# Three attention layers on one core: score operands stacked in 64 rows per head instead of 128

**Trace summary.** How to read it: one execution, slowest core, us unless ns; L and a number is a source line. 1 busy time by engine, 2 the same in 40 slices (tenths; PEclk the granted TensorE clock), 3 DMA queues, 4 the chain that set the end, 5 groups by cost and what they waited for, 6 DMA issues and landing times.

```text
span 529.1 us, 13604 instructions
## 1 busy us (share of the span) xinstructions
PE 433.9 (82%) x4921; PEld 296.0 (56%) x4921; DVE 377.0 (71%) x971; ACT 290.0 (55%) x659; POOL 172.4 (33%) x331
## 2 busy tenths in 40 slices
PE   5367989998998888888888886525499998999996
PEld 3145656665665656666656664311266665766653
DVE  3366788777786798898898884376367776877842
ACT  2104756766665647656665565320166665766773
POOL 8702364223332454564555456210101010010100
PEclk9988999999999999999999999755669999999998
DMA  3584335442453334553455421502113231323100
GB/s 104 157 170 115 68 91 123 105 115 61 96 124 93 67 91 99 127 140 98 105 135 128 93 62 35 120 0 64 34 39 65 48 76 37 78 45 77 38 24 13
DMA packets 56278, 44.41 MB, mean 84 GB/s; under 512 B 10018, under 2 KB 53396, under 8 KB 53908
## 3 DMA queue, kind: packets, MB, share of 16 engines
q1 hardware_dynamic: 56212, 43.54, 35.7%
HBM read 22.96 MB, written 20.55 MB: 82 GB/s over the span
## 4 chain that ended last, share of the span: by engine, by line
PE 42%; DMA 19%; issue 12%; DVE 11%; POOL 8%; ACT 5%; SPq 3%; ACTq 0%; POOLq 0%; DVEq 0%
PE ps_v L612 9%; DMA stk<-part_scr 8%; PE ps_b L547 8%; PE ps_a L566 7%; POOL pr L1099 6%; DMA stk<-cls_scr 5%; DMA max_scr<-mt 4%; DVE nm L896 3%; PE bench L667 2%; PE bench L700 2%; ACT pr L838 2%; PE bench L668 2%; PE bench L639 1%; SPq L459 1%; PE ps_a L580 1%
## 5 line engine op out<-in xcount | busy, mean ns | idle before, releaser
L896 DVE TENSOR_REDUCE nm<-ps_a 128x2 f32<-128x512 f32 (+2 forms) x368 | 222.2, 637 | 59.5 <-PE ps_a L566 58.4
L838 ACT ACTIVATE pr<-ps_b 128x384 f32<-128x384 f32 (+1 forms) x384 | 196.2, 528 | 79.3 <-PE ps_b L547 75.9
L566 PE MATMUL ps_a<-stk 96*128 96x256 bf16 (+2 forms) x768 | 135.0, 267 | 8.1 <-DMA stk<-cls_scr 8.0
L547 PE MATMUL ps_b<-stk 99*128 99x256 bf16 (+2 forms) x768 | 134.8, 259 | 4.8 <-ACT pr L838 4.4
L612 PE MATMUL ps_v<-pr,vv 128*32 128x256 f32 (+2 forms) x1536 | 89.5, 351 | 8.6 <-POOL pr L1099 7.9
L566 PEld LDWEIGHTS ps_a<-stk 96*128 96x128 bf16 x768 | 73.7, 102 | 34.3 <-DMA stk<-cls_scr 12.1
L1099 POOL TENSOR_SCALAR_AFFINE_SELECT pr<-pr 128x256 f32<-128x256 f32 (+1 forms) x128 | 65.0, 538 | 50.0 <-ACT pr L838 49.9
L547 PEld LDWEIGHTS ps_b<-stk 99*128 99x128 bf16 x768 | 64.1, 99 | 26.5 <-ACT pr L838 11.7
L612 PEld LDWEIGHTS ps_v<-pr,vv 128*32 128x32 f32 x1536 | 41.5, 110 | 37.7 <-POOL pr L1099 11.5
L1093 POOL TENSOR_SCALAR_AFFINE_SELECT pr<-pr 128x1024 f32<-128x1024 f32 x32 | 35.1, 1098 | 83.8 <-ACT pr L838 83.8
L777 ACT ACTIVATE mt<-bench 48x128 bf16<-48x128 bf16 (+1 forms) x48 | 12.9, 269 | 65.0 <-PE bench L639 64.9
(11 more groups left out here) (141 smaller groups left out, 537.6 us busy)
## 6 DMA issues: line engine op xcount, KB each, us to landing
stk<-part_scr SPq DMA_DIRECT2D x48, 384.0 KB
part_scr<-parts SPq DMA_DIRECT2D x48, 192.0 KB, 3.1
part_scr<-parts SPq DMA_DIRECT2D x48, 128.0 KB, 2.4
part_scr<-parts SPq DMA_DIRECT2D x48, 64.0 KB, 2.0
stk<-max_scr SPq DMA_DIRECT2D x96, 6.0 KB
out_dram<-xr SPq DMA_DIRECT2D x8, 128.0 KB, 3.7
xr<-in_x_dram SPq DMA_DIRECT2D x1, 896.0 KB, 5.7
max_scr<-mt SPq DMA_DIRECT2D x32, 12.0 KB
```

What stands on the lines that cost most here:

```text
L547: last = pe.matmul(ps_b[:, i % 2, at:at + b - a], stk[0:KB, buf, h, 1, t * P:(t + 1) * P], stk[0:KB, buf, h, 0, a:b], start=True, stop=True)
L566: return pe.matmul(dst, stk[0:KA, buf, h, 0, t * P:(t + 1) * P], stk[0:KA, buf, h, 1, a:b], start=start, stop=True, skip_group_check=True)
L838: act.activation(pr[:, i % RING, 0:wd], ps_b[:, i % 2, 0:wd], ACT.Exp, scale=SCALE).then_inc(exp_done, 1)
L896: dve.tensor_reduce(dst, src, AX.X, ALU.max, negate=True).then_inc(max_taken, 1)
```

**Starting point.**

| what | value |
|---|---|
| median of 3 runs | 529.95 us (527.9 to 530.71) |
| span of the profiled execution, beside that time | 529.1 us |
| TensorE matmul busy | 433.9 us (82%) |
| TensorE weight load busy, overlaps the matmuls | 296.0 us (56%) |
| VectorE busy | 377.0 us (71%) |
| ScalarE busy | 290.0 us (55%) |
| GpSimd busy | 172.4 us (33%) |
| first-pass matmuls (L566), 768 | 135.0 us |
| second-pass matmuls (L547), 768 | 134.8 us |
| row maxima on VectorE (L896), 368 | 222.2 us |
| transfers of the queue that fills `stk` and others, share of 16 engines | 35.7% |

**Reference program.**

```python
def reference(x, ctx, ...):
    x = x + attn(layernorm(x))         # scores = q k / sqrt(8), causal, softmax, v, projection
    x = x + xattn(layernorm(x), ctx)   # |i - j| <= 64
    x = x + classes(layernorm(x))
    return x

def classes(x):                        # REG = 5
    q, k, v = split(x @ W_qkv)
    sim = cosine(q_g, q[:, REG:]).mean over heads, scaled to 0..1
    pos = sim > 0.9
    x_pos, x_neg = masked_attn(pos), masked_attn(~pos)      # the register tokens are in both
    reg_out = (x_pos[:, :REG] + x_neg[:, :REG]) * 0.5
    tok_out = where(pos, x_pos[:, REG:], x_neg[:, REG:])
    return concatenate([reg_out, tok_out]) @ W_proj + b_proj
```

**Change tried.** A head's stack now takes one half of the partitions: heads 0 to 3 of a group (quad r = 0) lie in partitions 0 to 52, heads 4 to 7 (r = 1) in 64 to 116. The first pass takes the quads in the order 1, 0 while the second pass takes them in the order 0, 1. Loads of the stack, the class rows and the maxima are issued per half; the register queries come by transfers from DRAM and are laid out so that one matmul over all rows serves a head of each quad. The numbers of score buffers (3 and 2) are unchanged.

```diff
-    MROW = 96
+    G = 64
+    QD = HH // 2
+    MROW = CLS + 2
     KA = MROW
     KB = MROW + 3
+    NA, NB = 3, 2
...
         if k == CLASS:
-            return [("full", i) for i in range(HH)] + [("reg", 0)]
...
+        for r in (1, 0):
+            h = QD * r
+            if k == SELF:
+                c += [("tile0", h), ("tile1", h), ("tile1", h + 2)]
+            if k == CROSS:
+                c += [("window", h + j) for j in range(QD)]
+            if k == CLASS:
+                c += [("full", h + j) for j in range(QD)] + [("reg", h)]
...
-        stk = sb("stk", [P, 2, NH, 2, S], BF16)
-        qx = sb("qx", [P, 2, NH, 32], BF16)
+        stk = sb("stk", [P, 2, 2, QD, 2, S], BF16)
+        qx = sb("qx", [P, 2, 2, QD, 2, 32], BF16)
...
-                sp.dma_start(stk[0:CLS, buf, h0:h0 + HH],
-                             part_scr[u].rearrange("t (d h) s q -> (t d) h s q", d=HD)[:, h0:h0 + HH]
-                             ).then_inc(stack_sem(g), 16)
+                for r in range(2):
+                    sp.dma_start(stk[G * r:G * r + CLS, buf, g % 2],
+                                 part_scr[u].rearrange("t (d h) s q -> (t d) h s q", d=HD)[:, h0 + QD * r:h0 + QD * (r + 1)]
+                                 ).then_inc(stack_sem(g), 16)
+                    if kind(u) == CLASS:
+                        sp.dma_start(qx[G * r:G * r + CLS, buf, g % 2, :, r, 0:REG],
+                                     part_scr[u].rearrange("t (d h) s q -> (t d) h s q", d=HD)[
+                                         :, h0 + QD * r:h0 + QD * (r + 1), 0, 0:REG]).then_inc(stack_sem(g), 16)
...
-                    c = c.unsqueeze(1).broadcast_to([2, HH, S])
-                    sp.dma_start(stk[CLS:CLS + 2, buf, h0:h0 + HH, s, :], c).then_inc(stack_sem(g), 16)
+                    c = c.unsqueeze(1).broadcast_to([2, QD, S])
+                    for r in range(2):
+                        sp.dma_start(stk[G * r + CLS:G * r + CLS + 2, buf, g % 2, :, s, :], c).then_inc(stack_sem(g), 16)
...
-                for t in range(NT):
-                    sp.dma_start(stk[MROW:MROW + 3, buf, h0:h0 + HH, 0, P * t:P * (t + 1)],
-                                 m[:, HH * t:HH * (t + 1)]).then_inc(max_ready[g % 2], 16)
-                if kind(u) == CLASS:
-                    c = m[:, NT * HH:].rearrange("k a c -> k (a c)").rearrange("k (h r) -> k h r", h=HH)
-                    sp.dma_start(qx[MROW:MROW + 3, buf, h0:h0 + HH, :], c).then_inc(max_ready[g % 2], 16)
+                for r in range(2):
+                    at = G * r + MROW
+                    sp.dma_start(stk[at:at + 3, buf, g % 2, :, 0, :],
+                                 m[:, NT * QD * r:NT * QD * (r + 1)].rearrange("k (j t) q -> k j (t q)", t=NT)
+                                 ).then_inc(max_ready[g % 2], 16)
+                    if kind(u) == CLASS:
+                        sp.dma_start(qx[at:at + 3, buf, g % 2, :, r, :],
+                                     m[:, NT * HH + r].rearrange("k (j c) -> k j c", j=QD)
+                                     ).then_inc(max_ready[g % 2], 16)
...
-                    last = pe.matmul(ps_b[:, i % 2, at:at + b - a], stk[0:KB, buf, h, 1, t * P:(t + 1) * P],
-                                     stk[0:KB, buf, h, 0, a:b], start=True, stop=True)
+                    last = pe.matmul(ps_b[:, i % NB, at:at + b - a], stk[rows, buf, g % 2, j, 1, t * P:(t + 1) * P],
+                                     stk[rows, buf, g % 2, j, 0, a:b], start=True, stop=True)
...
-                    return pe.matmul(dst, stk[0:KA, buf, h, 0, t * P:(t + 1) * P], stk[0:KA, buf, h, 1, a:b],
+                    return pe.matmul(dst, stk[rows, buf, g % 2, h % QD, 0, t * P:(t + 1) * P],
+                                     stk[rows, buf, g % 2, h % QD, 1, a:b],
                                      start=start, stop=True, skip_group_check=True)
...
-                    for h in range(HH):
+                    for j in range(QD):
                         for t in range(NT):
-                            last = pe.matmul(bench[:, XC * i:XC * (i + 1)], stk[0:KB, buf, h0 + h, 1, P * t:P * (t + 1)],
-                                             qx[0:KB, buf, h0 + h, 0:XC], start=True, stop=True)
+                            last = pe.matmul(bench[:, 2 * XC * i:2 * XC * (i + 1)],
+                                             stk[:, buf, g % 2, j, 1, P * t:P * (t + 1)],
+                                             qx[:, buf, g % 2, j, :, 0:XC], start=True, stop=True)
...
-                        pool.tensor_copy(qx[0:CLS, buf, h0:h0 + HH, 0:REG],
-                                         stk[0:CLS, buf, h0:h0 + HH, 0, 0:REG]).then_inc(qx_ready, 1)
```

More of the change, by code:

```diff
@@ L44, in layer_kernel @@
     NM = NT * HH + 2
+    NSMALL = 10
+    NA, NB = 3, 2
     RING = 12
@@ L191, in max_chunks @@
         k = kind(g // 2)
[L192 to L196, removed]
-            return [("full", i) for i in range(HH)] + [("reg", 0)]
-        return []
+        c = []
+        for r in (1, 0):
[6 more added lines that the diff above has]
+                c += [("full", h + j) for j in range(QD)] + [("reg", h)]
+        return c
     chunk_base = {}
@@ L252, in layer_kernel @@
         neg_half = sb("neg_half", [P, NT * NH])
-        stk = sb("stk", [P, 2, NH, 2, S], BF16)
-        qx = sb("qx", [P, 2, NH, 32], BF16)
-        qx_cls = sb("qx_cls", [1, 2, 2, NH, 32], BF16)
+        stk = sb("stk", [P, 2, 2, QD, 2, S], BF16)
+        qx = sb("qx", [P, 2, 2, QD, 2, 32], BF16)
+        qx_cls = sb("qx_cls", [1, 2, 2 * NH // 2, 32], BF16)
         pr = sb("pr", [P, RING, 2 * S])
@@ L275, in layer_kernel @@
         mt = sb("mt", [3 * NM, 2, P], BF16)
-        px = sb("px", [P, HH, NT, XC])
+        px = sb("px", [P, QD, NT, 2, XC])
         otx = sb("otx", [P, 2, XC])
@@ L295, in layer_kernel @@
         cls_t = sb("cls_t", [4 * B * NT, P], BF16)
-        ps_a = ctx.enter_context(nc.psum_tensor("ps_a", [P, 3, 512], F32))
-        ps_b = ctx.enter_context(nc.psum_tensor("ps_b", [P, 2, 512], F32))
+        ps_a = ctx.enter_context(nc.psum_tensor("ps_a", [P, NA, 512], F32))
+        ps_b = ctx.enter_context(nc.psum_tensor("ps_b", [P, NB, 512], F32))
         ps_v = ctx.enter_context(nc.psum_tensor("ps_v", [P, 2, S], F32))
@@ L325, in layer_kernel @@
         stack_ready = [sem(f"stack_ready{i}") for i in range(4)]
-        qx_ready = sem("qx_ready")
         max_scores, max_taken, max_parts = map(sem, ["max_scores", "max_taken", "max_parts"])
@@ L384, in stack_count @@
                 if live(gg // 2):
-                    total += 16 * (1 + (2 if kind(gg // 2) == CLASS else 0))
+                    total += 16 * (2 + (6 if kind(gg // 2) == CLASS else 0))
             return total
@@ L391, in max_count @@
                 if live(gg // 2):
-                    total += 16 * (NT + 1 if kind(gg // 2) == CLASS else NT)
+                    total += 16 * (4 if kind(gg // 2) == CLASS else 2)
             return total
@@ L437, in stacks @@
                     sp.wait_ge(filled, turn("reg_scores", g - 4) + 1)
-                sp.dma_start(stk[0:CLS, buf, h0:h0 + HH],
-                             part_scr[u].rearrange("t (d h) s q -> (t d) h s q", d=HD)[:, h0:h0 + HH]
-                             ).then_inc(stack_sem(g), 16)
+                for r in range(2):
[6 more added lines that the diff above has]
+                                         :, h0 + QD * r:h0 + QD * (r + 1), 0, 0:REG]).then_inc(stack_sem(g), 16)
             def class_rows(g):
-                u, h0, buf = g // 2, HH * (g % 2), (g // 2) % 2
+                u, buf = g // 2, (g // 2) % 2
                 sp.wait_ge(cls_stored, 16)
@@ L500, in _ @@
                     for k in range(2):
-                        sp.dma_start(qx[CLS + k:CLS + k + 1], qx_cls[0:1, k]).then_inc(small_in, 16)
+                        for r in range(2):
+                            at = G * r + CLS + k
+                            sp.dma_start(qx[at:at + 1].rearrange("p b a j s c -> p (b a j) s c")[:, :, r, :],
+                                         qx_cls[0:1, k]).then_inc(small_in, 16)
                 if live((g + 1) // 2):
@@ L537, in second_pass @@
             def second_pass(g, c):
-                u, buf, h = g // 2, (g // 2) % 2, HH * (g % 2) + c
+                u, buf, r, j = g // 2, (g // 2) % 2, c // QD, c % QD
                 i = HH * half_no[g] + c
+                rows = slice(G * r, G * r + KB)
                 if c == 0:
                     pe.wait_ge(max_ready[g % 2], max_count(g))
-                if i >= 2:
-                    pe.wait_ge(exp_done, i - 1)
+                if i >= NB:
+                    pe.wait_ge(exp_done, i - NB + 1)
                 at = 0
                 for t, a, b in SPANS[kind(u)]:
-                    last = pe.matmul(ps_b[:, i % 2, at:at + b - a], stk[0:KB, buf, h, 1, t * P:(t + 1) * P],
-                                     stk[0:KB, buf, h, 0, a:b], start=True, stop=True)
```

(74 more changed lines are left out.)

**Outcome.** The edit cost 10.2% of the run time.

The changed kernel takes 589.19 us (median of 4 runs, 583.02 to 612.72) against 530.33 us before (4 runs, 527.9 to 533.68). It is slower, by a ratio of 1.1018 with a 95% interval of 1.0945 to 1.109. The profiled execution took 585.1 us and has a span of 583.4 us, 54.3 us more than before's 529.1. The ratio is taken over undisturbed runs, which is why it is a little smaller than that of the two medians.

A forecast was written before the change was run, and what follows sets the result against it. It took TensorE as the busiest engine where the change acts, and a serial transfer chain as the class stage's limit. Terms of -10, +14, +1 and -1.4 us gave about +3, rounded down to 531 us, range 517 to 545.

The forecast's parts named there:

- the gain on TensorE: All stages: second-pass and first-pass matmuls in different row halves overlap; half counted outside the class stage; -10 us over 32 groups.
- a mask matmul over all rows still stands between the passes: Self- and cross-attention: only the last first-pass matmul meets the next second pass, about 0.08 us per head.
- a serial chain: Class stage, maxima store to class rows' landing: six issues become twelve, 1.1 us more per group, +14 us over some 13.
- 1 for the start: Class stage: a longer start of the stage, +1 us.
- -1.4 at the last group: Class stage: the last group, with both passes, gives back 1.4 us.
- TensorE's gain cannot show there: Class stage: the next group's first pass waits for the class rows' landing, hiding the 0.2 us per head.
- The strongest way to the other side: Class stage: added issues hide entirely, groups follow TensorE down to VectorE's pace, 0.5 us per group, 513 us; faster overall 0.37.

**Why the prediction was wrong.**

The main cause of the slowdown is that the smaller number of rows makes TensorE change between 64-row and 128-row tiles 954 times, at about 0.1 us each. That is 95 us gross, of which the span shows 54: some of these places had a change of tile shape before (336 in all, 1084 after), the overlap gives part back, and TensorE had idle time to fill (8 of 60 us in cross-attention). With the rows alone lowered to 53 in the old kernel, and nothing else, the time was 597.35 us, ratio 1.1278; with the whole change but matmuls over all 128 rows, it was 534.09 us, ratio 1.0095. The forecast was 531 us, in a range of 517 to 545; 589.19 was measured.

The step that failed is the first, the gain on TensorE: it put the price of going into and out of a 64-row matmul at nothing. It said that the two row halves let the passes overlap, that in self- and cross-attention "a mask matmul over all rows still stands between the passes", and that 0.08 us per head were left to gain, -10 us over 32 groups after what other engines take. The overlap was right: starts in the two halves are 0.01 us apart, and where the two passes meet, their four matmuls (two each) take 0.28 us (241.00 to 241.28), a step included, instead of 0.33 (240.92 to 241.25 before). But the mask that the forecast saw standing between the passes, as a mere limit of the gain, is a 128-row matmul, and each goes with a step into it and one out of it. A cross-attention head pays some 0.2 us for the pair, and in that stage fewer than a third of the second-pass matmuls (70 of 229) start beside a first-pass one. Self-attention went from 136.4 to 162.1 us and 15 groups of cross-attention from 149.5 to 158.5: +35 us instead of -10. With the masks brought into 64 rows (half of the mask left out), the two were at 132.3 and 148.7 us. Nor does the forecast gain show then: with all matmuls over 128 rows, and no overlap at all, they were at 132.1 and 148.1, and VectorE was busy for 52.8 of 60 us in cross-attention with the masks in 64 rows.

This could have been seen before. The old kernel has such steps between its values pass, which writes 32 columns of the array, and its score matmuls: two first-pass matmuls of 256 columns take 0.22 us to the next score matmul, but 0.31 to a values matmul (455.05 to 455.36 in its timeline).

The size of the loss in self-attention has a second part. At full granted clock in both traces, from the seventh group on, ten groups take 93.1 us instead of 85.0, or 0.8 us more each. The first six take 69.0 instead of 51.4. The trace of the kernel before has the clock at 1.00 (2.4 GHz) from 47.0 us on, that of the changed kernel has its first record of it at 87.7. In the stretch without a record a mask matmul of 256 columns is followed by the next matmul after 0.33 us, and after 0.22 us later on, which the timeline shows:

```profile
72.51 0.40 PE L594 MATMUL ps_a<-mask_c,identb 128*128 128x256 bf16 x1
72.84 0.61 PE L584 MATMUL ps_a<-stk 50*128 50x256 bf16 x2
...
102.61 0.28 PE L594 MATMUL ps_a<-mask_c,identb 128*128 128x256 bf16 x1
102.83 0.39 PE L584 MATMUL ps_a<-stk 50*128 50x256 bf16 x2
```

The 0.11 us between them is 256 columns at 1.2 GHz (0.213 us) less 256 at 2.4 (0.107). So the changed kernel ran its first groups at the lower level, and about 12 of the 17.6 us lost there are the clock's, if the steps cost 0.8 to 0.9 us per group there too. Why the clock rose late wasn't tried; it came with the steps: 39 to 47 us in four kernels (the old one, the old one with the new transfers, the changed one over all 128 rows, all without such steps, and the one with masks in 64 rows, which has 538), 58 us in the old kernel with 53 rows (950 steps) and 88 in the changed one (954). Whether the steps or the fewer rows themselves bring it is open: in the class stage the three kernels with 53 rows have a mean granted clock of 0.80 to 0.89, the other three 0.95 to 0.97.

The class stage came out near its forecast, from the cause that was named, but the sizes met partly by luck. The forecast had a serial chain there, from the store of the row maxima over the transfer issues behind it to the landing of the class rows, whose issues grow from six to twelve: 1.1 us for each of 13 groups, 14 us in all, 1 for the start and -1.4 at the last group. The stage grew by 12.1 us. With the transfers of the change alone in the old kernel it grew by 13.6 us and the time was 543.05 us, ratio 1.0264; with the whole change over all 128 rows, at a granted clock like that of before, it grew by 9.6. The six added issues take 2.3 us or more, but the chain grew by only 0.86 us (7.08 to 7.94 in the mean of 14 groups): in the examples 4.7 us were left after the last issue began before, 1.7 after. The price per group was 0.65 us (first exponential of the first class group to that of the last, 135.2 us before and 145.0 after, over 15 groups). The last group, where the forecast had 1.4 us to gain, took 2.2 us more; the clock was at 1.2 GHz from 558.7 us on. Also right was that TensorE's gain cannot show there: it went from 58.9 to 49.7 of 60 us and the stage got longer.

The strongest way to the other side, added issues hidden and the class groups down at VectorE's pace, did not happen.

**What to carry to other kernels.**

Before operands are cut to 64 rows or less, list the matmuls that stand between them and count the steps between tile shapes. If full-width work is interleaved, each step costs about 0.1 us here, which is as much as a 256-column matmul, and an overlap of two such matmuls pays for one step at most. Either bring the work between into the same tiles or sort it so that tiles of one shape run in long stretches; and when a stage is bound by a serial chain of transfer issues, look what each further issue (0.3 to 0.4 us here) can hide behind: six more, 2.3 us of issuing, made the chain 0.86 us longer and each group 0.65 us.

**What had not been expected of the hardware.**

Fewer rows alone can make a kernel slower: contracting over 53 rows instead of 99 cost 12.8%, with the matmuls' own pace at the full clock unchanged (0.18 us for two of 192 columns). By estimate some 20 of its 66 us were taken by the lower clock in the class stage: it stood at 1.2 GHz up to 478.2 us, although TensorE was busy without a break from 440 us on. An issue of a transfer with 10-byte pieces took SyncE's queue 0.42 us, no less than that of 192 KB of stack (0.31 to 0.44 us); in 8 of the 14 class loads of the changed kernel one of these issues took 1.0 to 2.0 us, and why is open. And a stretch of a trace without a clock record is shown as 1.00 in the windows although the matmuls' spacing gives the lower level: their starts are the safer reading.
